# Attention scores over 640 keys: 256 and 384 columns in the two banks in place of 512 and 256

### What is the reference?

```python
q = _apply_rope(q, sin, cos, half)
k = _apply_rope(k, sin, cos, half)
qg = q.reshape(b, t, HKV, GROUP, DH)
att = jnp.einsum('bthgd,bshd->bhgts', qg, k) / np.float32(np.sqrt(DH))
att = jnp.where(causal[None, None, None, :, :], att, -jnp.inf)
att = jax.nn.softmax(att, axis=-1)
y = jnp.einsum('bhgts,bshd->bthgd', att, v).reshape(b, t, d)
```

### What does the change do?

Where a row is 640 keys wide, it begins at column 256 of its two banks: 256 columns lie in the first bank and 384 in the second. The matmuls, the mask, the maximum and the exponential use the shifted place. Rows of all other widths lie and are computed as before.

```diff
+        def row_begins(n):
+            return BANK - 2 * P if width(n) == 5 * P else 0
+
+        def row_of_scores(n):
+            return ps_s[n % S_RING][:, row_begins(n):row_begins(n) + width(n)]
...
-                banks = 1 + tt // CHUNK
-                for m in range(banks):
-                    first = m * BANK
-                    wide = max(min(width(n) - first, BANK), 2 * P)
+                at = row_begins(n)
+                first, end = 0, BANK - at
+                while first < width(n):
+                    wide = max(min(width(n) - first, end - first), 2 * P)
                     for part in range(2):
-                        nc.tensor.matmul(out[:, first:first + wide], qT[:, v % Q_RING, h, :],
+                        nc.tensor.matmul(out[:, at + first:at + first + wide], qT[:, v % Q_RING, h, :],
                                          kT[group % 2][:, part, first:first + wide],
-                                         start=(part == 0), stop=(part == 1 and m < banks - 1))
-                nc.tensor.matmul(out[:, width(n) - P:width(n)], K.ident_h[:], K.mask[:], start=False, stop=True)\
+                                         start=(part == 0), stop=(part == 1 and end < width(n)))
+                    first, end = end, end + BANK
+                nc.tensor.matmul(out[:, at + width(n) - P:at + width(n)], K.ident_h[:], K.mask[:], start=False, stop=True)\
                     .then_inc(s_done, 1)
...
-                nc.scalar.activation(probabilities(prob, n), ps_s[n % S_RING][:, 0:width(n)].rearrange("p (j k) -> p j k", k=P),
+                nc.scalar.activation(probabilities(prob, n), row_of_scores(n).rearrange("p (j k) -> p j k", k=P),
...
-                nc.vector.tensor_reduce(neg_max[:, n % ROWS:n % ROWS + 1], ps_s[n % S_RING][:, 0:width(n)], axis=AX.X, op=ALU.max,
+                nc.vector.tensor_reduce(neg_max[:, n % ROWS:n % ROWS + 1], row_of_scores(n), axis=AX.X, op=ALU.max,
```

### What does the profiler show before the change?

How to read it: one execution, slowest core, us unless ns; L and a number is a source line. 1 busy time by engine, 2 the same in 40 slices (tenths; PEclk the granted TensorE clock), 3 DMA queues, 4 the chain that set the end, 5 groups by cost and what they waited for, 6 DMA issues and landing times. The chain is left out here.

```text
span 2504.2 us, 35283 instructions
## 1 busy us (share of the span) xinstructions
PE 2403.2 (96%) x13050; PEld 1921.0 (77%) x13065; DVE 1621.0 (65%) x2673; ACT 1188.3 (47%) x2287; POOL 885.3 (35%) x930
## 2 busy tenths in 40 slices
PE   7999999999999999999999799999899999999797
PEld 6888888887888878888888678888678787878443
DVE  4433333337898898988988586444355656565797
ACT  3111111117999999999999521110142323131398
POOL 0121221214666666666666321111011101010497
PEclk9999999999999999999999899999889999999899
DMA  6333333343444444444543544433202212212365
GB/s 225 128 118 128 125 126 112 107 138 112 118 114 110 110 118 111 116 108 107 127 104 91 171 178 156 160 135 135 101 30 80 89 72 81 79 59 76 122 239 202
DMA packets 236297, 301.67 MB, mean 120 GB/s; under 512 B 15456, under 2 KB 156768, under 8 KB 236128
## 3 DMA queue, kind: packets, MB, share of 16 engines
q1 hardware_dynamic: 236128, 299.43, 37.6%
HBM read 165.15 MB, written 117.44 MB: 113 GB/s over the span
## 5 line engine op out<-in xcount | busy, mean ns | idle before, releaser
L837 POOL TENSOR_SCALAR prob<-prob,factor 128x640 f32<-128x640 f32 (+7 forms) x512 | 377.7, 751 | 287.1 <-DVE factor L811 286.8
L805 DVE TENSOR_REDUCE neg_max<-ps_s 128x1 f32<-128x640 f32 (+7 forms) x512 | 386.1, 754 | 91.2 <-PE ps_s L730 84.9
L777 ACT ACTIVATE prob<-ps_s,neg_max 128x640 f32<-128x640 f32 (+7 forms) x512 | 382.2, 747 | 60.1 <-DVE neg_max L805 54.2
L815 DVE TENSOR_TENSOR pT_lo<-ps_t,pT_hi 128x512 fp32r<-128x512 f32 x576 | 382.0, 679 | 4.2 <-ACT pT_hi L784 3.5
L727 PE MATMUL ps_s<-kT,qT 128*128 128x512 f32 (+2 forms) x1536 | 382.1, 359 | 0.8
L784 ACT ACTIVATE pT_hi<-ps_t 128x512 fp32r<-128x512 f32 x576 | 336.9, 601 | 15.0 <-PE ps_t L741 10.7
L727 PEld LDWEIGHTS ps_s<-kT,qT 128*128 128x128 f32 x1536 | 269.2, 189 | 60.8 <-issue 10.8
L741 PE MATMUL ps_t<-ident_r,prob_words 128*128 128x128 f32 x2304 | 270.3, 248 | 6.1 <-DVE pT_lo L815 2.7
L756 PE MATMUL ps_o<-pT_hi,v_sb 128*128 128x512 f32 x576 | 260.1, 452 | 1.2 <-ACT y_both L789 0.9
L741 PEld LDWEIGHTS ps_t<-ident_r,prob_words 128*128 128x128 f32 x2304 | 230.8, 141 | 26.3 <-DVE pT_lo L815 3.5
L345 PE MATMUL ps_w<-xT_hi,w_qkv_hi 128*128 128x512 f32 x768 | 244.0, 399 | 0.7 <-DVE w_qkv_lo L484 0.7
(11 more groups left out here) (167 smaller groups left out, 4000.2 us busy)
## 6 DMA issues: line engine op xcount, KB each, us to landing
qT_all<-split SPq DMA_DIRECT2D x128, 256.0 KB, 2.5
qT<-qT_all SPq DMA_DIRECT2D x128, 256.0 KB, 3.1
x_in<-x SPq DMA_DIRECT2D x64, 512.0 KB, 3.4
x_in<-in_x SPq DMA_DIRECT2D x64, 256.0 KB, 3.8
kT<-kT_all SPq DMA_DIRECT2D x32, 512.0 KB, 6.7
y_low<-y_both SPq DMA_DIRECT2D x128, 128.0 KB, 2.2
yT<-y_sb SPq DMA_DIRECT2D x128, 128.0 KB, 2.9
x_res<-in_x SPq DMA_DIRECT2D x32, 512.0 KB, 3.4
```

The source lines that it names most:

```text
L777: nc.scalar.activation(probabilities(prob, n), ps_s[n % S_RING][:, 0:width(n)].rearrange("p (j k) -> p j k", k=P), ACT.Exp, bias=neg_max[: ...
L805: nc.vector.tensor_reduce(neg_max[:, n % ROWS:n % ROWS + 1], ps_s[n % S_RING][:, 0:width(n)], axis=AX.X, op=ALU.max, negate=True).then_inc ...
L815: nc.vector.tensor_tensor(pT_lo[:, k % PT, :], ps_t[k % T_RING][:], pT_hi[:, k % PT, :].bitcast(F32), ALU.subtract)\
L837: nc.gpsimd.tensor_scalar(row, row, factor[:, n % ROWS:n % ROWS + 1], 1.0, ALU.mult, ALU.mult).then_inc(p_normed, 1)
```

### How fast was the old version?

| what | before |
|---|---|
| median of 3 runs | 2506.59 us |
| the profiled execution: its own time | 2506.3 us |
| the profiled execution: span | 2504.2 us |
| TensorE matmul busy | 2403.2 us (96%) |
| VectorE busy | 1621.0 us (65%) |
| ScalarE busy | 1188.3 us (47%) |
| GpSimd busy | 885.3 us (35%) |
| score matmuls (line 727), 1536 of them | 382.1 us |

### What was expected?

TensorE was taken to bound the attention; 64 rows of 640 keys would save 6.4 to 7.4 us, less about half a microsecond for waits, giving 2500.6 us, between 2498.3 and 2504.5 in 8 cases of 10.

### Faster or slower?

Change in run time: -0.22%.

The changed kernel takes 2500.11 us (median of 10 runs, 2498.89 to 2501.71) against 2506.14 us before (median of 10 runs): 6.0 us less, a ratio of 0.9978 with a 95% interval of 0.997 to 0.9987.

The account below looks back on a forecast made before the run.

Parts of the forecast that it names:

- That TensorE is the bound there: In the attention between 900 and 1100 us, TensorE is busy for 199.58 of 200 us, ScalarE for 182.66 us.
- The price of a row: A 640-key row, first matmul to mask, falls from 0.69 to 0.59 us by pieces timed in other rows.
- the two sums of the prediction: Saving over 64 rows of 640 keys: 6.4 us at 0.10 us a row, 7.4 us at 0.115 us by columns alone.
- What VectorE and ScalarE pay for the new place: Both still read 640 columns over two banks, so they were given the same time.
- the wait for an exponential in the ring of two buffers: TensorE reaches the row after next 0.1 us sooner and may wait; about 0.5 us allowed, together with transpose buffers.
- the transpose buffer: TensorE may meet one that VectorE still holds; covered by the same allowance of about half a microsecond.
- The reading behind that term: Score matmuls waited only 2.6 us for an exponential in 700 us of attention, in 14 short waits: nearly absent.
- the lower sum that it leaned on: Saving of 6.4 us over 64 rows of 640 keys, from 0.10 us less a row.
- The slower outcome: Shifted order meets new waits, 0.2 us at each of 64 rows, ending near 2513 us; chance of slower 0.05.

### Why was the prediction right, and where a step of it was off?

The prediction was 2500.6 us with a range of 2498.3 to 2504.5, and a faster kernel as the likeliest; 2500.11 us was measured. The main cause of the gain is the one that it gave: TensorE sets the pace in the attention, and a row of 640 keys sends 1280 columns in place of 1536. With the row in its new place but padded to 1536 columns again the kernel took 2505.21 us, no different from the 2505.72 us of the kernel before on the same chip.

- **That TensorE is the bound there** held: it was busy for 199.58 of 200 us before and for 199.49 after, with the same time on the other engines, and the attention became shorter. This busy share doesn't show the wait told below: in the changed kernel the last product with the values ahead of it is booked from 921.83 to 922.22 us, though two such products start 0.23 us apart (919.03 and 919.26 us), so most of the idle time is counted as busy.
- **The price of a row** came from rows of other widths: 0.35 us for two matmuls of 384 columns and 0.24 us for two of 256 make 0.59 us against 0.69 us. Measured were 0.59 us, and 0.66 us for the rows that follow a transpose, which took 0.77 us before. The saving was 0.11 us a row, 7.3 us in all, at the upper of the two sums of the prediction (6.4 and 7.4 us).
- **What VectorE and ScalarE pay for the new place**: nothing, as forecast. The maximum takes 824 ns before and after, the exponential 798 and 799 ns.
- **The term that was mis-sized is the wait for an exponential in the ring of two buffers.** The prediction took off about half a microsecond for it and for the transpose buffer. It is 16 x 0.115 = 1.8 us: the first 512-key row needs the buffer of the third 640-key row, the chain of that row's maximum and exponential is as long as before (2.12 us from its mask to the next weight load), and so TensorE waits for exactly what the fourth row saves. With that maximum cut to 256 columns in both kernels the wait was gone and the change brought 6.7 us by the medians, and 7.0 us by the time that TensorE takes in the trace from each first 640-key row to the end of the 512-key rows, where it is 5.4 us with the whole maximum. At the transpose buffers nothing was lost: the waits of the transposes for VectorE's low parts, which free these buffers, are 3.5 us before and 3.6 us after.
- **The reading behind that term was the weak step.** The prediction argued from 2.6 us of waits for the exponential that such waits were nearly absent. Those waits stand ahead of another row, the second of 384 keys; the view books the waits ahead of the first 512-key row under "issue", 4.8 us in the 16 groups before the change and 6.7 us after it. The kernel before already lost about 2.0 us there: with the maximum of the third row cut to 512 columns, the stretch of its 640-key and 512-key rows became 0.12 us shorter in each of the 16 groups, and its time fell from 2505.72 us to 2502.89 us on the same chip.
- Of the forecast, 6.0 us were expected of the attention. A saving 0.9 us above the lower sum that it leaned on and a wait 1.3 us above its allowance make 5.5 us by these terms; between the first score and the last 5.3 us were measured in the two profiled executions. That the medians differ by 6.0 us lies within their interval (a ratio of 0.997 to 0.9987 is 3.3 to 7.5 us). So it is luck in part that the forecast came within 0.5 us: the row saved more and the wait took more than was put down, and the two errors largely cancel.
- **The slower outcome**, waits at places that had none at 0.2 us for each of the 64 rows, did not come: the wait grew at one place a group, and by no more than the fourth row had saved.

### What carries over to other kernels?

Where a matmul is padded to a least width, look for a split of the same row into two pieces that both reach that width, before paying for padding or for narrow pieces: here a row of 640 keys took 0.59 us as pieces of 256 and 384 columns, 0.64 us as 512 and 128, and 0.70 us as 512 and 256, half of the 256 being padding. A saving on the engine that sets the pace counts only as far as the next wait of that engine; in a ring of two buffers measure the chain from the producer over its consumers back to the producer, and see which of the shortened instructions lie within it. Read such waits from the timeline, as the distance between two instructions, since a view by releasers may book them under another name.

### What did the runs show of the hardware?

- **A wait of TensorE costs more than its length.** In the changed kernel the first 512-key row of a group takes 0.55 us, as its first weight load had to wait for the buffer (load at 922.21, matmul at 922.24 us); with the maximum of the third 640-key row cut to 256 columns the load runs ahead (971.58 and 971.82 us) and the row takes 0.47 us. 640-key rows behind transposes, whose load starts 0.04 us ahead (920.78 and 920.82 us), take 0.66 us and not 0.59 us. The same 0.07 us in both cases. A lead of 0.10 us was enough: the kernel before has it ahead of that 512-key row when the maximum is cut to 512 columns, and the row takes 0.47 us. That the load which is not under an earlier matmul is the reason was not tried by itself. The Trainium skill, "TensorE: Matmul & The Clock Gate", section "Architectural detail: the array is 16× 32×32, not 1× 128×128", says that TensorE's queue "can pull LDWEIGHTS ahead of in-flight MATMULs"; the trace agrees where nothing waits, with the 0.24 us of lead above.
- **A matmul of 128 columns with a weight load of its own costs 0.087 us**, not half of the 0.12 us of one with 256: (0.64 - 0.466) / 2 in 640-key rows computed as 512 and 128 columns, where a 512-key row that doesn't wait takes 0.466 us. Eight transposes of 128 columns run at the same rate: from 920.13 to the next score matmul at 920.82 us, 0.69 / 8 = 0.086 us. The Trainium skill, "TensorE: Matmul & The Clock Gate", section "Back-to-back issue gap", has about 81 ns for 128 columns in such a stream of loads and matmuls, which is near the trace. For 512 columns that section of the Trainium skill has about 131 ns; here two products with the values, of float32r, start 0.23 us apart (919.03 and 919.26 us), and the measurement decides.
